# Semaphores of a finished stage are cleared in front of the next block, without a barrier of their own

## The chip, the cores and the metric

The kernel runs on one core of a Trainium2 chip. The metric is the device time of one execution in microseconds; the time before is the median of three executions.

## The reference, cut to what matters

Four transformer-like layers work on x of 4 x 512 x 512 (f32). Each adds an attention part and a feed-forward part of the normed rows to x:

```python
x = x + _L0_attn_ref(layernorm(x), ...) + _L0_ffn_ref(...)   # linear attention with a memory; routed LoRA
x = x + _L1_attn_ref(layernorm(x))      + _L1_ffn_ref(...)   # autocorrelation; LoRA
x = x + _L2_attn_ref(layernorm(x), ...) + _L2_ffn_ref(...)   # causal attention, 32 heads; clustered linear
x = x + _L3_attn_ref(layernorm(x), ...) + _L3_ffn_ref(...)   # causal attention, 32 heads; 16 routed experts
```

The change touches none of this arithmetic, only what stands between the stages.

## The kernel before

The program is ten stages, one after the other: `layer0`, `layer1`, `project` (layer 2), `attend`, `finish2`, `project` (layer 3), `place`, `experts`, `attend`, `finish3`. Each stage is one block, in which the five engines run programs of their own, in step by counting semaphores; each batch of 512 rows is handled as four tiles of 128 x 512. Stages pass their data through DRAM and through SBUF tiles that are loaded ahead for the next stage. A block ends in a drain of each engine and a barrier of all engines. After it, as the stage's ExitStack closes, `give_back` clears the stage's semaphores on GpSimd and puts up a second barrier (L44), so that no engine enters the next stage before the clearing is done. `adopt` passes the semaphores of tiles loaded ahead to the stage that uses them, so that each stage gives back once.

Of the kernel before, what the change touches and what calls it, by code (L numbers as in the profile page):

```python
# [25 lines left out]
class Semaphores:  # L26
# [10 lines left out]
    def adopt(self, other):  # L37
        self.held += other.held
        other.held = []

    def give_back(self):
        if self.held:
            self.nc.clear_and_free_semaphores(self.held)
            self.nc.all_engine_barrier()  # L44

class Chain:
# [107 lines left out]
def layer0(nc, x_in, x_out, following, wq, bq, zb, mt, wo, wb, bb, wr, la, lb, sel, ident_d):  # L155

    with ExitStack() as ctx:
# [93 lines left out]
        def drains(b, stage, t=NT - 1):  # L251
            return b * DRAINS + stage * NT + t + 1

        block = ctx.enter_context(nc.Block())

        @block.sync
        def _(sp):
# [426 lines left out]
def layer1(nc, x_in, x_out, front, following):  # L684

    with ExitStack() as ctx:
# [77 lines left out]
        y_stored = sem("y_stored")  # L764
        PAIRED = (0, 2, 1, 3)
        NFW = 7
        block = ctx.enter_context(nc.Block())

        @block.sync
        def _(sp):  # L770
# [557 lines left out]
def project(nc, tag, nk, scratch, front, entry=None, gate=None, xn_d=None, router=None, shared=None):  # L1328
# [10 lines left out]
    with ExitStack() as ctx:  # L1339
# [112 lines left out]
        def bank(kind, b, c):  # L1452
            return pT[:, place[kind, b, c] % 2]

        block = ctx.enter_context(nc.Block())

        @block.sync
        def _(sp):
# [390 lines left out]
def attend(nc, tag, nk, entry, o_d, following=None, select=False):  # L1849
# [9 lines left out]
    with ExitStack() as ctx:  # L1859
# [53 lines left out]
        NL = entry.NL  # L1913
        SCALE = HD ** -0.5

        block = ctx.enter_context(nc.Block())
        o_g = o_d.rearrange("b p t g m -> b g p t m")

        def store_o(sp, i, one, g):
# [369 lines left out]
def finish2(nc, x_out, front, following, shared):  # L2289

    with ExitStack() as ctx:
# [23 lines left out]
        xb_ready = sem("xb_ready")  # L2315
        y_ready = sem("y_ready")
        y_stored = [sem("y_stored_even"), sem("y_stored_odd")]
        block = ctx.enter_context(nc.Block())

        @block.sync  # L2320
        def _(sp):
# [74 lines left out]
def attention_scratch(nc, tag, nk):  # L2396

    kw = NG * nk * HD
    xt_d = nc.dram_tensor(tag + "xt", (NB, P, KC, S), F32).ap()
    q_d = nc.dram_tensor(tag + "q", (NB, KC, 2, 2, GW, S), F32).ap()  # L2400
    k_d = nc.dram_tensor(tag + "k", (NB, 2, kw // P, P // (nk * HD), nk * HD, S), F32).ap()
    v_d = nc.dram_tensor(tag + "v", (NB, NG, P, NT * nk * VW), F32).ap()
    o_d = nc.dram_tensor(tag + "o", (NB, P, NT, NG, GW), F32).ap()
    return (xt_d, q_d, k_d, v_d), o_d
# [59 lines left out]
def finish3(nc, final, routed, ys_d, x_out):  # L2464
# [3 lines left out]
    with ExitStack() as ctx:  # L2468
# [32 lines left out]
        y_psum = sem("y_psum")  # L2501
        y_ready = sem("y_ready")
        stored = [sem("stored_even"), sem("stored_odd")]
        block = ctx.enter_context(nc.Block())
        NU = KC + 1

# [127 lines left out]
def place(nc, keep, places, tri, le, kx, tid, weights, shared):  # L2634
# [4 lines left out]
    with ExitStack() as ctx:  # L2639
# [45 lines left out]
        expert_ready = sem("expert_ready")  # L2685
        tok_psum = sem("tok_psum")
        token_ready = sem("token_ready")
        block = ctx.enter_context(nc.Block())
        chosen = CHOSEN[:].rearrange("p b t e -> p (b t) e")
        gates = GATES[:].rearrange("p b t e -> p (b t) e")  # L2690

# [121 lines left out]
def experts(nc, weights, places, xn_d, ys_d, ident_d, entry):  # L2813
# [4 lines left out]
    with ExitStack() as ctx:  # L2818
# [35 lines left out]
        y_ready = sem("y_ready")  # L2854
        stored = [sem("stored_even"), sem("stored_odd")]
        ys_v = ys_d.rearrange("(k p) d -> k p d", p=P)
        block = ctx.enter_context(nc.Block())

# [316 lines left out]
def build(nc, x, out, arrays):  # L3176

    x1, x2, x3 = (nc.dram_tensor(f"x{n}", (NB, S, D), F32).ap() for n in (1, 2, 3))
    wqkv2, cos2, sin2, asg, cidx, wo2, w2, b2, mq2, mk2, pick2, ident2 = arrays[2]
    (wqkv3, cos3, sin3, wo3, wr, rsel, rb, rbias, ws, eb3, w12, w3, b12, tri, le, kx, tid, mq3, mk3, pick3,  # L3180
     ident3) = arrays[3]

    with ExitStack() as rows_held:
        with ExitStack() as spectra_held:
            spectra = Spectra(spectra_held, nc, x1, *arrays[1], side="right")
            layer0(nc, x, x1, spectra, *arrays[0])
            rows2 = Rows(rows_held, nc, "c_", x2, wqkv2, cos2, sin2, ident2, side="left")
            layer1(nc, x1, x2, spectra, rows2)

        scratch2, o2 = attention_scratch(nc, "c_", 1)  # L3190
        sel = nc.dram_tensor("c_sel", (D,), F32).ap()
        entry_held, finish_held = ExitStack(), ExitStack()
        entry = Entry(entry_held, nc, "d_", 1, scratch2, (ident2, mq2, mk2, pick2), 4, side="right")
        project(nc, "c_", 1, scratch2, rows2, entry=entry, gate=(asg, cidx, sel))
    front = Finish2(finish_held, nc, x2, scratch2[0], sel, o2, wo2, w2, b2, ident2)
    attend(nc, "d_", 1, entry, o2, following=front, select=True)
    entry_held.close()

    scratch3, o3 = attention_scratch(nc, "f_", GH)
    hs = nc.dram_tensor("s_hs", (NB, P, 2, S), F32).ap()  # L3200
    shared_held, rows_held, weights_held = ExitStack(), ExitStack(), ExitStack()
    shared = Shared(shared_held, nc, scratch3[0], ws, hs, (wr, rsel, rb, rbias), side="right")
    rows3 = Rows(rows_held, nc, "f_", x3, wqkv3, cos3, sin3, ident3, side="right")
    finish2(nc, x3, front, rows3, shared)
    finish_held.close()

    xn = nc.dram_tensor("f_xn", (NB * S, D), F32).ap()
    ys = nc.dram_tensor("j_ys", (NBLK * P, D), F32).ap()
    with ExitStack() as ctx:
        def sb(name, shape, dt=F32):  # L3210
            return ctx.enter_context(nc.sbuf_tensor("l_" + name, shape, dt))

        GATES = sb("GATES", [P, NB, NT, NE3])
        CHOSEN = sb("CHOSEN", [P, NB, NT, NE3])
        SLOT = sb("SLOT", [P, TOPK, TT], I32)
        GATE = sb("GATE", [P, TOPK, TT])
        TOKEN = sb("TOKEN", [P, NBX], I32)
        EXPERT = sb("EXPERT", [1, NBX], I32)
        project(nc, "f_", GH, scratch3, rows3, xn_d=xn, router=(GATES, CHOSEN), shared=shared)
        rows_held.close()  # L3220
        with weights_held:
            weights = Experts(weights_held, nc, w12, w3, b12)
            place(nc, (GATES, CHOSEN), (SLOT, GATE, TOKEN, EXPERT), tri, le, kx, tid, weights, shared)
            shared_held.close()
            entry = Entry(ctx, nc, "g_", GH, scratch3, (ident3, mq3, mk3, pick3), 2, side="right")
            experts(nc, weights, (TOKEN, EXPERT), xn, ys, ident3, entry)
        final = Final(ctx, nc, x3, hs, o3, wo3, ws, eb3, ident3)
        attend(nc, "g_", GH, entry, o3, following=final)
        finish3(nc, final, (GATES, SLOT, GATE), ys, out)

# [19 lines left out]
```

## Time and profile before

| what | us |
|---|---|
| device time, median of three (lowest) | 2208.52 (2206.51) |
| profiled execution: its own time | 2206.43 |
| profiled execution: span of the trace | 2204.7 |
| TensorE matmuls busy | 2052.6 (93% of the span) |
| VectorE busy | 1160.8 (53%) |
| ScalarE busy | 719.3 (33%) |
| GpSimd busy | 418.3 (19%) |

```text
span 2204.7 us, 30295 instructions
## 1 busy us (share of the span) xinstructions
PE 2052.6 (93%) x9701; PEld 1195.9 (54%) x9702; DVE 1160.8 (53%) x3018; ACT 719.3 (33%) x1202; POOL 418.3 (19%) x612
## 2 busy tenths in 40 slices
PE   7999999898879699999989899995999899999899
PEld 4444444455545366666544444443666577777644
DVE  1446365688747477777501255423333667676433
ACT  1111111244512155655610122210233355555510
POOL 1000000122326122222321122202443100000050
PEclk9999999999989799999999999997999799999999
DMA  7030110121137757776753345379544477777582
GB/s 292 0 119 0 58 54 4 58 90 58 58 113 176 167 93 122 126 124 120 158 213 126 113 135 185 116 236 276 153 146 140 78 129 128 129 129 128 139 282 91
DMA packets 144868, 278.90 MB, mean 126 GB/s; under 512 B 56973, under 2 KB 67349, under 8 KB 131894
## 3 DMA queue, kind: packets, MB, share of 16 engines
q1 hardware_dynamic: 129942, 233.36, 41.9%
q0 software_dynamic: 6560, 21.50, 3.7%
q10 hardware_dynamic: 8272, 22.88, 3.0%
q8 instruction: 48, 0.79, 0.2%
q14 instruction: 46, 0.38, 0.1%
HBM read 188.22 MB, written 85.26 MB: 124 GB/s over the span
## 5 line engine op out<-in xcount | busy, mean ns | idle before, releaser
L2017 ACT ACTIVATE g_PT<-g_pS 128x1024 f32<-128x1024 f32 (+1 forms) x192 | 165.9, 882 | 128.6 <-PE g_pS L2150 125.9
L2017 ACT ACTIVATE d_PT<-d_pS 128x1024 f32<-128x1024 f32 (+1 forms) x192 | 163.4, 881 | 121.3 <-PE d_pS L2147 119.3
L2069 DVE CUSTOM_DVE_ANT_0 g_MS<-g_pX,g_MASK 128x512 f32<-128x512 f32 (+1 forms) x256 | 152.5, 623 | 91.8 <-PE g_pX L2131 86.7
L2069 DVE CUSTOM_DVE_ANT_0 d_MS<-d_pX,d_MASK 128x512 f32<-128x512 f32 (+1 forms) x256 | 152.8, 623 | 74.0 <-PE d_pX L2131 70.3
L1816 PE MATMUL f_pA<-f_W,f_XT 128*128 128x512 f32 x384 | 175.8, 600 | 5.9 <-PEq L44 5.9
L2131 PE MATMUL d_pX<-d_KS,d_QS 96*128 96x256 f32 (+3 forms) x512 | 159.6, 377 | 22.9 <-DVEq L2061 14.4
L2131 PE MATMUL g_pX<-g_KS,g_QS 96*128 96x256 f32 (+3 forms) x512 | 162.4, 383 | 6.8 <-DVEq L2061 4.4
L2044 POOL TENSOR_SCALAR_AFFINE_SELECT d_PT<-d_PT 128x512 f32<-128x512 f32 x128 | 81.3, 637 | 279.3 <-ACT d_PT L2017 279.3
L2147 PE MATMUL g_pS<-g_QS,g_KS 104*128 104x256 f32 (+3 forms) x512 | 132.2, 337 | 2.1 <-ACT g_PT L2017 1.8
L2131 PEld LDWEIGHTS d_pX<-d_KS,d_QS 96*128 96x128 f32 x512 | 84.9, 196 | 66.3 <-DVE d_MX L2069 29.6
L496 PE MATMUL a_pO<-a_MW,a_SG 128*128 128x512 f32 x256 | 119.8, 604 | 0.0
L471 PE MATMUL a_pQ<-a_XT,a_WQ 128*128 128x512 f32 x256 | 115.6, 594 | 0.0
L2147 PE MATMUL d_pS<-d_QS,d_KS 104*128 104x256 f32 (+3 forms) x512 | 110.0, 326 | 2.7 <-ACT d_PT L2017 2.6
L1816 PEld LDWEIGHTS f_pA<-f_W,f_XT 128*128 128x128 f32 x384 | 69.5, 192 | 77.6 <-issue 77.6
L1816 PE MATMUL c_pA<-c_W,c_XT 128*128 128x512 f32 (+1 forms) x256 | 99.6, 529 | 8.8 <-PEq L44 8.8
L2131 PEld LDWEIGHTS g_pX<-g_KS,g_QS 96*128 96x128 f32 x512 | 85.3, 197 | 39.5 <-DVE g_MX L2069 16.9
L2981 PE MATMUL j_pU<-m_W,j_XT 128*128 x392 | 98.7, 396 | 3.0 <-issue 3.0
L403 DVE SCALAR_TENSOR_TENSOR a_XR<-a_pO,a_RD,a_XR 128x512 f32<-128x512 f32 x128 | 92.1, 746 | 12.3 <-PE a_pO L496 8.8
L2981 PEld LDWEIGHTS j_pU<-m_W,j_XT 128*128 128x128 f32 x392 | 71.6, 192 | 44.9 <-issue 36.8
L2147 PEld LDWEIGHTS g_pS<-g_QS,g_KS 104*128 104x128 f32 x512 | 90.3, 192 | 8.0 <-ACT g_PT L2017 3.1
L2150 PE MATMUL g_pS<-g_MB,g_identb 128*128 128x128 f32 (+2 forms) x352 | 90.2, 256 | 0.0
L311 ACT ACTIVATE a_RL<-a_pQ,a_BQ 128x512 f32<-128x512 f32 x32 | 22.0, 687 | 206.4 <-PE a_pQ L471 206.4
(389 smaller groups left out, 3616.0 us busy)
## 6 DMA issues: line engine op xcount, KB each, us to landing
d_QS<-c_q SPq DMA_DIRECT2D x64, 256.0 KB, 4.4
d_KS<-c_k SPq DMA_DIRECT2D x128, 128.0 KB, 5.6
g_QS<-f_q SPq DMA_DIRECT2D x64, 256.0 KB, 4.4
g_KS<-f_k SPq DMA_DIRECT2D x128, 128.0 KB, 5.5
m_W<-in_w SPq DMA_DIRECT2D x12, 1024.0 KB, 15.1
j_ys<-j_Y SPq DMA_DIRECT2D x48, 256.0 KB, 3.2
f_v<-f_V SPq DMA_DIRECT2D x4, 1088.0 KB, 4.6
g_V<-f_v SPq DMA_DIRECT2D x32, 136.0 KB, 2.7
```

Source lines behind the costliest of these rows:

```text
L311: act.activation(RL[:, h % 2], pQ[:, 0], ACT.Relu, bias=BQ[:, h:h + 1]).then_inc(relu_ready, 1)
L403: dve.scalar_tensor_tensor(X[:, t], pO[:, t], RD[:, h % 2, t:t + 1], X[:, t], ALU.mult, ALU.add).then_inc(drained, 1)
L471: ins = pe.matmul(pQ[:, 0], WQ[:, c, h * P:(h + 1) * P], XT[:, c], start=(c == 0), stop=(c == KC - 1))
L496: pe.matmul(pO[:, t], SG[:, h % NSG, t * P:(t + 1) * P], MW[:, h], start=True, stop=True).then_inc(out_psum, 1)
L1816: ins = pe.matmul(pA[:, t % 2, m, 0:width], XT[b % 2][:, c, t * P:(t + 1) * P], W[:, c, at:at + width], start=(c == 0), stop=(c == KC - 1))
L2017: act.activation(PT[i % 2][:, heads[0]:heads[-1] + 1, OFF[j]:OFF[j] + N], scores_of(u), ACT.Exp, scale=SCALE).then_inc(exp_ready, 1)
L2044: pool.affine_select(diagonal, diagonal, [[0, GH], [1, P]], ALU.is_ge, 0.0, base=0, channel_multiplier=-1).then_inc(kept, 1)
L2069: dve.tensor_tensor_reduce(MS[:, u, 0:N], maxima_of(i * TOPS, u)[:, 0], MASK[:, S - N:S], 1.0, -BIG, ALU.add, ALU.max, MX[:, t, h:h + 1]). ...
L2131: ins = pe.matmul(out[:, e], QS[i][0:SM - 2 * GH, h, t * P:N], KS[i][0:SM - 2 * GH, h, 0:N], start=(e == 0), stop=not masked)
L2147: ins = pe.matmul(out[:, f], KS[i][:, heads[f], j * P:(j + 1) * P], QS[i][:, heads[f], j * P:S], start=(f == e), stop=select and f == e + ...
L2150: ins = pe.matmul(out[:, e:e + together, 0:P], identb[:], MB[:, 1].unsqueeze(1).to_broadcast([P, together, P]), start=False, stop=True)
L2981: ins = pe.matmul(pU[:, i % 2, 0:2 * P], XT[i % 2][:, c], W12[:, bass.ds(e, 1), c].rearrange("p e m -> p (e m)"), start=(c == 0), stop=(c ...
```

## The change

`give_back` only notes the semaphores as spent. A new function, `retire`, clears what is noted; it is called in front of each stage's block, and once more at the program's end, there with a barrier. Eight of the ten blocks are opened with `no_gpsimd_drain=True`; those of `experts` and `finish3`, in which GpSimd issues indirect transfers, are opened as before.

```diff
+    spent = []
+
     def give_back(self):
-        if self.held:
-            self.nc.clear_and_free_semaphores(self.held)
-            self.nc.all_engine_barrier()
+        Semaphores.spent += self.held
+        self.held = []
+
+    @staticmethod
+    def retire(nc):
+
+        if Semaphores.spent:
+            nc.clear_and_free_semaphores(Semaphores.spent)
+            Semaphores.spent = []
...
-        block = ctx.enter_context(nc.Block())
+        Semaphores.retire(nc)
+        block = ctx.enter_context(nc.Block(no_gpsimd_drain=True))
...
+        Semaphores.retire(nc)
         block = ctx.enter_context(nc.Block())
         NU = KC + 1
...
         finish3(nc, final, (GATES, SLOT, GATE), ys, out)
+    Semaphores.retire(nc)
+    nc.all_engine_barrier()
```

The middle form stands in front of eight blocks, the form after it in front of the two others.

## Rows read from the trace of the kernel before

**Rows 1.** One line (L157), the end of the first block: engine, operation, count, ns, start us

```profile
L157 POOLq EVENT_SEMAPHORE  x2: 17/17/17, 413.9 to 413.9; - x2
L157 POOLq DRAIN  x1: 1564/1564/1564, 379.3 to 379.3; - x1
...
L157 SPq COMPARE_BRANCH  x1: 33/33/33, 413.7 to 413.7; - x1
...
L157 PEldq EVENT_SEMAPHORE  x1: 51/51/51, 414.0 to 414.0; - x1
```

**Rows 2.** One line (L44), the ten barriers after clearing: first and last start us

```profile
L44 PEldq DRAIN  x10: 13/13/13, 414.1 to 2204.1; - x10
L44 POOLq DRAIN  x10: 34/40/40, 414.5 to 2204.5; - x10
...
L44 PEldq EVENT_SEMAPHORE  x10: 51/51/51, 414.7 to 2204.7; - x10
```

**Rows 3.** Timeline of the second stage's start: start us, us, engine, line, operation

```profile
414.77 0.36 SPq L774 DMA_DIRECT2D b_XR<-x  x1
```

More of the change, by code:

```diff
@@ L766, in layer1 @@
         NFW = 7
-        block = ctx.enter_context(nc.Block())
+        Semaphores.retire(nc)
+        block = ctx.enter_context(nc.Block(no_gpsimd_drain=True))
         @block.sync
@@ L1453, in bank @@
             return pT[:, place[kind, b, c] % 2]
-        block = ctx.enter_context(nc.Block())
+        Semaphores.retire(nc)
+        block = ctx.enter_context(nc.Block(no_gpsimd_drain=True))
         @block.sync
@@ L1914, in attend @@
         SCALE = HD ** -0.5
-        block = ctx.enter_context(nc.Block())
+        Semaphores.retire(nc)
+        block = ctx.enter_context(nc.Block(no_gpsimd_drain=True))
         o_g = o_d.rearrange("b p t g m -> b g p t m")
@@ L2317, in finish2 @@
         y_stored = [sem("y_stored_even"), sem("y_stored_odd")]
-        block = ctx.enter_context(nc.Block())
+        Semaphores.retire(nc)
+        block = ctx.enter_context(nc.Block(no_gpsimd_drain=True))
         @block.sync
@@ L2503, in finish3 @@
         stored = [sem("stored_even"), sem("stored_odd")]
+        Semaphores.retire(nc)
         block = ctx.enter_context(nc.Block())
@@ L2687, in place @@
         token_ready = sem("token_ready")
-        block = ctx.enter_context(nc.Block())
+        Semaphores.retire(nc)
+        block = ctx.enter_context(nc.Block(no_gpsimd_drain=True))
         chosen = CHOSEN[:].rearrange("p b t e -> p (b t) e")
@@ L2856, in experts @@
         ys_v = ys_d.rearrange("(k p) d -> k p d", p=P)
+        Semaphores.retire(nc)
         block = ctx.enter_context(nc.Block())
@@ L3229, in build @@
         finish3(nc, final, (GATES, SLOT, GATE), ys, out)
+    Semaphores.retire(nc)
+    nc.all_engine_barrier()
 def kernel(**inputs):
```

## The prediction

> The change acts at ten stage ends, not inside the stages. At the first of them the block's own barrier lets TensorE and GpSimd through at 414.0 us, and it ends when SyncE, the last one in, has seen its store land (it branches at 413.7) [rows 1]. Then every engine goes through the barrier of the semaphore clearing: TensorE's queue drains at 414.1, GpSimd, which clears first, only at 414.5, and the engines are let out at 414.7 [rows 2]; the next stage's first work starts at 414.77 [rows 3]. So 0.7 us lie here between two barriers in which no engine works, and all of it is on the path, since nothing overlaps a barrier.
>
> The change takes nine of these ten second barriers away; the tenth stays at the end of the program. The other crossings cost alike, for instance from 622.0 to 622.8 us in the second. Nine times about 0.7 us is 6.3 us. Two things take some back. The clearing itself stays, about 0.4 us on GpSimd (413.9 to 414.5 less a barrier's handshake), and it now delays GpSimd's first work alone; only a stage that opens on a GpSimd result, such as the one that gathers rows, keeps that delay, so there 0.3 us is gained and not 0.7. And an engine still has to branch to its next program. I take 0.5 us off for both.
>
> The drain that goes with the no-drain blocks is worth nothing by these rows: GpSimd's lasted 1.56 us, but from 379.3 us, and was over 33 us before SyncE came [rows 1]. The waits for stores, several us at each stage end, stay.
>
> The strongest way to the other side: with the stages started at other distances, transfers or TensorE's granted clock fall less well, as in the slices of the page where the clock reads 0.7 instead of 0.9, and if that took hold of five more slices of 55 us the kernel would take about 2260 us.
>
> The sum is 2208.5 less 5.8, which is 2202.7 us; as the before's lower runs lie at 2206.5, I say 2202 us, range 2196 to 2208. Chances: faster by over 2% 0.01, within 2% 0.98, slower by over 2% 0.01.

## The result and the profile after

| | before | after |
|---|---|---|
| device time, median us | 2207.95 (8 runs) | 2201.17 (8 runs) |
| profiled execution, its span | 2204.7 | 2198.6 |
| TensorE matmuls busy | 2052.6 | 2055.2 |

The ratio to before is 0.9966, 95% interval [0.9952, 0.9979]: by the medians 6.8 us less, by the ratio 7.5 us, with 4.6 and 10.6 us at the ends of the interval. Two single executions, one of the kernel before (2633.93 us) and one of an experiment below (3252.93 us), were disturbed, and the ratios leave them out.

The end of the first block in the changed kernel, where before it had the lines of [rows 1] (line L165: engine, operation, count, ns min/median/max, first and last start us):

```profile
L165 PEldq EVENT_SEMAPHORE  x2: 51/51/51, 409.1 to 414.5; - x2
...
L165 POOLq EVENT_SEMAPHORE  x2: 17/17/17, 414.4 to 414.5; - x2
...
L165 SPq COMPARE_BRANCH  x1: 33/33/33, 414.1 to 414.1; - x1
```

GpSimd's drain is gone from this end, and each engine has two semaphore instructions, one as it arrives (TensorE at 409.1) and one to be let out (414.5). From SyncE's branch to the exit it takes 0.40 us, a little more than the 0.32 us of before (413.66 to 413.99).

The second barrier of [rows 2] is left at the end of the program alone (L3247); the clearing (L51) now has no barrier behind it at the nine other places:

```profile
L51 POOLq DRAIN  x28: 49/66/126, 414.6 to 2197.8; - x28
L51 POOLq EVENT_SEMAPHORE_RANGE_CLEAR  x28: 44/68/291, 414.7 to 2198.2; - x28
```

```profile
L3247 PEldq DRAIN  x1: 13/13/13, 2197.5 to 2197.5; - x1
L3247 POOLq DRAIN  x1: 85/85/85, 2198.3 to 2198.3; - x1
...
L3247 PEldq EVENT_SEMAPHORE  x1: 51/51/51, 2198.5 to 2198.5; - x1
```

The clearing of the kernel before, in the same columns:

```profile
L43 POOLq DRAIN  x21: 53/80/126, 414.0 to 2204.3; - x21
L43 POOLq EVENT_SEMAPHORE_RANGE_CLEAR  x21: 46/109/291, 414.2 to 2204.4; - x21
```

A clear covers a range of numbers. As semaphores are now given back only after the next stage has taken its own, a stage's numbers seem to lie in more pieces: all kernels of this study that give them back late have 28 clears for one turn of clearing, and all that give them back at once have 21.

The first work of the second stage, which before started at 414.77 [rows 3], by the timeline of the changed kernel (start us, us, engine, line, operation, idle before it and what ended that):

```profile
414.62 0.36 SPq L784 DMA_DIRECT2D b_XR<-x  x1
414.67 0.49 DVE L932 TENSOR_SCALAR b_BL<-b_BL,b_CF 128x512 f32<-128x512 f32 x1 [4.86 <-PEq L165]
415.09 0.10 POOL L1111 MEMSET c_HALF<- 128x4 f32 x1 [33.89 <-POOLq L165]
```

SyncE and VectorE go ahead 0.1 to 0.2 us after the block's barrier; GpSimd, which clears meanwhile, comes at 415.09, about 0.45 us behind them. Reading each stage end like this, from the branch of the engine that arrives last to the next stage's first work, gives, by the times of the traces:

| stage end | before, us | after, us |
|---|---|---|
| `layer0` | 1.11 | 0.48 |
| `layer1` | 1.24 | 0.46 |
| `project` (layer 2) | 1.06 | 0.48 |
| `attend` (layer 2) | 1.18 | 0.49 |
| `finish2` | 1.02 | 0.46 |
| `place` | 1.44 | 0.49 |
| `experts` | 1.07 | 0.38 |
| `attend` (layer 3) | 1.31 | 0.48 |
| sum of the eight | 9.43 | 3.72 |

Eight crossings give 5.7 us, 0.71 us each. The ninth, the end of the second `project`, cannot be read in this way, as no branch of its last engine is recorded. It earned next to nothing. Its second barrier let the engines out at 1468.3 us, but the next stage's first work, a matmul, waited for the landing of a load (`s_XT`) that was issued at 1457.2 us, before the stage end. The line is from the timeline of the kernel before:

```profile
1469.48 1.22 PE L1218 MATMUL i_pH<-s_XT,s_WS 128*128 128x512 f32 x1 [4.15 <-DMA s_XT<-f_xt]
```

and the same in the changed kernel, where the load was issued at 1454.3 us:

```profile
1466.41 1.22 PE L1228 MATMUL i_pH<-s_XT,s_WS 128*128 128x512 f32 x1 [4.00 <-DMA s_XT<-f_xt]
```

From issue to matmul it took 12.3 us before and 12.1 us after. At the program's end the clearing is longer, as it has three pieces in place of two: from SyncE's last branch to the end of the span it took 1.06 us before and 1.57 us after, 0.5 us more. The spans differ by 6.1 us; eight crossings less the 0.5 us are 5.2 us. The other 0.9 us are the net of larger moves of single stages. Here is what each stage took from barrier exit to barrier exit, less the crossing in front of it where that can be read, so that the second barrier is not in these numbers, and how long TensorE was busy in it at the half level of its granted clock (1.2 of 2.4 GHz):

| stage | before, us | after, us | TensorE busy at the half level, before and after, us |
|---|---|---|---|
| `project` (layer 2) | 132.2 | 131.0 | 8.6 and 9.4 |
| `attend` (layer 2) | 354.3 | 356.7 | 20.3 and 26.6 |
| `finish2` | 130.3 | 129.1 | 5.5 and 3.4 |
| `attend` (layer 3) | 373.2 | 372.5 | 22.9 and 21.0 |
| `layer0`, ahead of any crossing | 414.0 | 414.5 | 23.9 and 23.9 |

The other five moved by 0.6 us or less each. In `project`, 1.9 us of the 9.4 belong to two matmuls at its end; at its start TensorE worked 8.6 us at the half level before and 7.5 after. Over the whole span TensorE was busy at the half level for 102.1 us before and 107.6 us after, which fits its busy time, 2.6 us longer after the change. The longest move is that of the `attend` of layer 2. Its start, in the view of busy times by stretch (bounds us; length, then busy us and count of PE, PEld, DVE, ACT, POOL; granted clock, DMA share, GB/s), in the kernel before and in the changed kernel:

```profile
756.50:779.60 23.10, 20.22 (x51) 11.69 (x52) 15.58 (x45) 1.61 (x2) 0.00 (x0) 0.50 0.62 94
779.60:781.60 2.00, 1.79 (x9) 1.29 (x8) 1.84 (x5) 1.37 (x2) 0.28 (x1) 0.99 0.00 0
```

```profile
753.70:779.80 26.10, 23.18 (x58) 14.04 (x59) 17.52 (x50) 3.10 (x4) 0.65 (x1) 0.50 0.55 84
779.80:781.80 2.00, 1.79 (x8) 1.02 (x8) 1.89 (x9) 1.51 (x2) 0.13 (x1) 0.99 0.26 32
```

TensorE's first matmul came 2.7 us earlier after the change, but the granted clock rose at the same time. The changed kernel has one more stretch at the half level near the end of this stage, 3.4 us from 1097.3 us. `finish2` went the other way: with the crossing into it, from barrier exit to barrier exit, it took 131.5 us before and 129.6 us after. Its start, in the same view, in the kernel before:

```profile
1110.00:1112.00 2.00, 0.00 (x0) 0.00 (x0) 0.00 (x0) 0.00 (x0) 0.21 (x2) 0.68 0.00 0
1112.00:1114.00 2.00, 1.90 (x9) 1.69 (x10) 0.00 (x0) 0.60 (x1) 2.00 (x2) 0.50 0.56 131
1114.00:1116.00 2.00, 2.00 (x10) 1.84 (x10) 0.00 (x0) 1.32 (x3) 2.00 (x3) 0.50 0.98 404
1116.00:1118.00 2.00, 2.00 (x4) 0.76 (x3) 0.00 (x0) 0.48 (x1) 0.84 (x1) 0.61 0.96 345
```

and in the changed kernel:

```profile
1109.70:1111.70 2.00, 0.74 (x4) 0.77 (x5) 0.00 (x0) 0.00 (x0) 0.45 (x2) 0.81 0.16 16
1111.70:1113.70 2.00, 2.00 (x11) 1.63 (x10) 0.00 (x0) 1.19 (x2) 2.00 (x2) 0.50 0.83 266
1113.70:1115.70 2.00, 2.00 (x8) 1.30 (x8) 0.00 (x0) 1.20 (x2) 2.00 (x3) 0.84 0.89 334
```

TensorE stood idle for 4.75 us before its first matmul there, and for 3.94 us after the change. In both its granted clock is then at the half level. Before, it works at that level from 1112.10 to about 1117.6 us (0.61 in the last stretch is 0.78 of it at the half level), 5.5 us. After, it is from 1110.96 to about 1114.3 us (0.84 is 0.32 of the stretch), 3.4 us. Some 2.1 us less at half speed is about 1 us less time, as an estimate from these rows.

### The profile page after: what moved, and what is told of

Read it like the earlier page. It is cut to its first block and busy times, and to the rows that moved or that the text cites. A ratio compares the mean times of both kernels' runs of the same rounds, so it can differ in the third digit from the quotient of the medians.

```text
span 2198.6 us, 30234 instructions
## 1 busy us (share of the span) xinstructions
PE 2055.2 (93%) x9701; PEld 1195.8 (54%) x9702; DVE 1160.3 (53%) x3018; ACT 719.4 (33%) x1202; POOL 417.0 (19%) x612
## 5 line engine op out<-in xcount | busy, mean ns | idle before, releaser
L412 DVE SCALAR_TENSOR_TENSOR a_XR<-a_pO,a_RD,a_XR 128x512 f32<-128x512 f32 x128 | 92.1, 747 | 12.3 <-PE a_pO L505 8.8
```

What stands on the lines that cost most here:

```text
L412: dve.scalar_tensor_tensor(X[:, t], pO[:, t], RD[:, h % 2, t:t + 1], X[:, t], ALU.mult, ALU.add).then_inc(drained, 1)
```

## The experiments

Each run comes with runs of the kernel before on the same chip; the medians of those were 2209.06 us in the first four experiments and 2208.24 us in the last two. The theory is that the gain is the nine second barriers and the clearing that stood in front of them. The rivals are the drain that was dropped, and, within the crossing, the handshake of the barrier alone.

### The drain alone

```diff
-        block = ctx.enter_context(nc.Block())
+        block = ctx.enter_context(nc.Block(no_gpsimd_drain=True))
```

in six places that open the same eight blocks (`project` and `attend` are opened twice), on the kernel before.

> The kernel before, with only the second half of the change: the eight blocks without indirect transfers end without GpSimd's drain; clearing and its barrier stay where they were. Theory (the time came from the second barrier, not from the drain): in the kernel before GpSimd's drain was over long before the last engine reached the block's barrier at every one of these ends, so the ratio to before is 1.000, between 0.9985 and 1.0015, and the crossings (last engine's branch to the next stage's first work) stay at 1.0 to 1.4 us. Rival (the drain was on the path, or the no-drain block ends in a cheaper barrier): crossings shrink by 0.2 us or more each and the kernel lands 2 to 7 us below before, at 2201 to 2206 us.

Measured: 2209.09 us, ratio 1.0007 [0.9988, 1.0026]. The block's end took the new form, and its exit comes 0.4 us after SyncE's branch:

```profile
L157 PEldq EVENT_SEMAPHORE  x2: 51/51/51, 408.0 to 413.4; - x2
...
L157 SPq COMPARE_BRANCH  x1: 33/33/33, 413.0 to 413.0; - x1
```

and the next stage's first work comes at 414.16 us, 1.19 us after the branch (1.11 before). The drain earned nothing that can be seen in the time. The crossings went past the expected 1.4 us: they took 1.07 to 1.50 us, and the eight together 10.5 us in place of 9.4. At five ends of the new form the exit came 0.40 to 0.42 us after the last branch, in place of 0.32 to 0.34, and at two ends (`project` of layer 2 and `finish2`) 0.69 and 0.68 us. So by the crossings this half of the change costs a little.

### The clearing alone

```diff
-        block = ctx.enter_context(nc.Block(no_gpsimd_drain=True))
+        block = ctx.enter_context(nc.Block())
```

in the six places, eight blocks, of the changed kernel.

> The changed kernel, with the plain block ends of before: only the clearing is put in front of the next block and its barrier taken away. Theory: the whole gain comes from this half, so about 6.5 us below before, ratio 0.997, crossings of about 0.5 us as in the changed kernel. Rival (the drain half earned a share): 2 to 6 us slower than the changed kernel, ratio 0.998 to 1.000.

Measured: 2200.19 us, ratio 0.9954 [0.9933, 0.9975]. The whole gain is there. The crossings took 0.38 to 0.41 us, 0.40 on average, in place of 0.47 in the changed kernel: against the kernel before they are 0.78 us shorter and not 0.71. The times of the two kernels without second barriers (2200.19 and 2201.17 us) are too near to tell this apart. `finish2` with its crossing took 129.6 us here too.

### The barrier back, ahead of the clearing

```diff
-    def retire(nc):
+    def retire(nc, final=False):
 
         if Semaphores.spent:
+            if not final:
+                nc.all_engine_barrier()
             nc.clear_and_free_semaphores(Semaphores.spent)
...
-    Semaphores.retire(nc)
+    Semaphores.retire(nc, final=True)
     nc.all_engine_barrier()
```

> The changed kernel with a barrier of all engines put back at each of the nine crossings, but ahead of the clearing, so that the engines wait for the handshake and not for the clearing. Theory A (the 0.7 us of a crossing is about 0.4 us of clearing on GpSimd that all the others wait for, and about 0.3 us of handshake): crossings of about 0.8 us, the kernel 2 to 3 us above the changed one and 3.5 to 4.5 us below before, ratio 0.998. Theory B (the barrier itself costs it all and the clearing hides in it): crossings back at 1.0 to 1.4 us, time back at that of before, ratio 1.000.

Measured: 2208.48 us, ratio 1.0001 [0.9979, 1.0023]. The crossings, by theory A 0.8 us, are 0.71 to 0.81 us at six of the eight ends, but 1.10 and 1.07 us at two (`project` of layer 2 and `finish2`), where already the block's own barrier let the engines out 0.3 us later than elsewhere. Their mean is 0.86 us, between the 1.18 of before and the 0.47 of after. The sum of the eight is 3.2 us above the changed kernel, so the crossings stand with theory A. The time does not: it is where theory B put it, 7.3 us above the changed kernel by the medians, though its interval just reaches the 0.998 of theory A. The profiled execution shows where some more went. Barrier exit to barrier exit, the `attend` of layer 3 took 382.9 us in it, with TensorE busy at the half level of its clock for 39.9 us, against 374.3 us with 22.9 before and 372.8 us with 21.0 after; and `layer0`, which lies ahead of every crossing, took 417.8 us against 414.0 and 414.5. That is one execution, and its own time, 2217.09 us, is the highest of the ten runs. So of the 7.3 us the crossings account for 3.2, and the cause of the rest stays open. The time decides nothing between A and B; the next experiments price the two parts apart.

### Ten more barriers at each stage end

```diff
             self.nc.clear_and_free_semaphores(self.held)
-            self.nc.all_engine_barrier()
+            for _ in range(11):
+                self.nc.all_engine_barrier()
```

on the kernel before.

> The kernel before with ten further barriers after each of its ten second barriers, a hundred in all, nothing else changed; this prices one barrier without clearing. Theory A (0.3 us of handshake, the rest of the crossing is clearing): 25 to 30 us above before, about 2235 us, ratio 1.012. Theory B (a barrier costs the whole 0.7 us): about 70 us above, 2278 us, ratio 1.032.

Measured: 2240.43 us, ratio 1.0151 [1.0101, 1.0201]. A hundred more barriers cost 31.4 us by the medians (22 to 44 us by the interval), 0.31 us each; the span grew by 32.9 us. At the first stage end the profile shows the eleven barriers in a row:

```profile
L45 PEldq DRAIN  x11: 8/8/13, 410.6 to 414.6; - x11
L45 POOLq DRAIN  x11: 34/34/101, 410.9 to 414.5; - x11
...
L45 PEldq EVENT_SEMAPHORE  x11: 51/51/51, 411.1 to 414.8; - x11
```

From the first release at 411.1 to the eleventh at 414.8 it is 3.7 us for ten, 0.37 us each. The time is a little above the 25 to 30 us of theory A and far from the 70 us of theory B: a handshake is nearly half of the 0.7 us that a crossing lost.

### Clearing six times over, in the path

```diff
             self.nc.clear_and_free_semaphores(self.held)
+            for i in range(5):
+                self.nc.clear_and_free_semaphores([self.nc.alloc_semaphore(f"{self.tag}again{i}_{j}")
+                                                   for j in range(len(self.held))])
             self.nc.all_engine_barrier()
```

> The kernel before, with each stage's clearing done six times over ahead of its second barrier (five times more, on semaphores taken anew and given back at once); nothing else changed. In the trace of before the ten clearings hold GpSimd for about 5.7 us in all (from its exit from the block's barrier to its drain for the second one). Theory (all engines wait for the clearing): five times that, 25 to 30 us above before, about 2236 us, ratio 1.012 to 1.014. Rival (a crossing is made of the barrier's handshake, and the clearing hides in it): under 5 us above before.

Measured: 2232.35 us, ratio 1.0101 [1.0070, 1.0131], 24.1 us above before by the medians. That is 0.48 us for each of the 50 extra turns, just under the expected 25 to 30 us. By the traces the clearings took 31.5 us in all, from GpSimd's exit from the block's barrier to the end of the last clear, and 5.8 us in the kernel before, so 0.51 us for an extra turn. The rival (under 5 us) is out. The second barrier of the first stage end shows who waits for whom:

```profile
L47 PEldq DRAIN  x10: 13/13/13, 414.0 to 2230.2; - x10
L47 POOLq DRAIN  x10: 40/40/40, 416.7 to 2232.6; - x10
...
L47 PEldq EVENT_SEMAPHORE  x10: 51/51/51, 416.9 to 2232.8; - x10
```

TensorE is at the barrier at 414.0 us, GpSimd at 416.7, and TensorE gets out at 416.9.

### Clearing six times over, where the change puts it

The same five extra turns, in `retire` of the changed kernel.

> The changed kernel, with each clearing done six times over in the place that the change gives it. Only GpSimd is held up, by 2 to 4 us more at each stage's start; at the program's end the clearing stands in front of the last barrier, so its five extra turns (5 x about 1 us) are on the path there. Theory (at most stage starts no engine waits for GpSimd; experts, whose gathers it issues, is the exception): 5 us at the end and up to 4 us in experts and finish3, so 5 to 10 us above the changed kernel, about 2208 us. Rival (the clearing stays on the path through GpSimd, so moving it earned nothing and the whole gain was the handshake): 25 to 30 us above the changed kernel, about 2229 us.

Measured: 2211.63 us, ratio to before 1.0013 [1.0000, 1.0026]; that is about 10 us above the changed kernel (1.0013 against 0.9966), at the upper end of the theory's 5 to 10 us, and 7.6 us by the spans (2206.2 against 2198.6). Barrier exit to barrier exit, `project` and `attend` of layer 2, `finish2`, the second `project` and `finish3` took within 0.3 us of what they take in the changed kernel (`place` 0.6 us more), though GpSimd started late in each. `experts` took 203.1 us in place of 199.4, and the program's end 2.7 us more, not the expected 5; `layer0`, which no clearing precedes, was 3.1 us shorter in this execution. The start of `experts`, by the timeline:

```profile
1513.86 0.34 SPq L2882 DMA_DIRECT2D j_ident<-in_ident  x1
...
1519.72 0.09 POOL L2909 MEMSET j_HOLD<- 1x3 f32 x1 [21.70 <-issue]
...
1520.61 1.21 POOL L2906 DMA_INDIRECT j_X<-f_xn,j_IX  x1 [0.28 <-issue]
```

and the same start in the changed kernel:

```profile
1515.19 0.34 SPq L2879 DMA_DIRECT2D j_ident<-in_ident  x1
...
1516.09 0.09 POOL L2906 MEMSET j_HOLD<- 1x3 f32 x1 [17.94 <-issue]
...
1516.97 1.21 POOL L2903 DMA_INDIRECT j_X<-f_xn,j_IX  x1 [0.28 <-issue]
```

With the extra turns the first gather is issued 6.75 us after SyncE's first work, and without them 1.78 us. The first expert matmul follows the gather by 16.1 us (at 1536.7) in one and by 16.2 us (at 1533.2) in the other. So in `experts` the clearing is on the path through GpSimd. At the five other starts it is not, as the theory had it; in `layer1` (1.7 us) and in the `attend` of layer 3 (2.3 us) the profiled execution was longer, which one execution can't tell from scatter: the latter took 372.8 to 382.9 us in five profiled executions of kernels without extra turns and without the ten more barriers.

## Why the prediction was right, and which of its terms were off

The prediction gave 2202 us, range 2196 to 2208; the median is 2201.17 us, 6.8 us below before, ratio 0.9966 [0.9952, 0.9979]. Its sum of terms was a gain of 5.8 us; the 0.7 us beyond that only leaned on lower executions of the kernel before. The main cause is the one it named: at the stage ends all engines stood through a second barrier with the semaphore clearing in front of it, and this time is gone. From the last engine's branch to the next stage's first work it was 1.0 to 1.4 us and is now 0.38 to 0.49 us, 0.71 us less on average at the eight ends that can be read. With only the clearing and its barrier changed, and GpSimd's drain left in, the kernel took 2200.19 us (ratio 0.9954), the whole gain.

**About 0.7 us per crossing, nine times, all of it on the path.** Right in size, 0.71 us, but it holds for eight ends and not for nine. At the end of the second `project` the second barrier let the engines out at 1468.3 us, but the next stage's first matmul still waited, until 1469.5 us, for the landing of a load issued at 1457.2 us. From the load's issue to that matmul it took 12.3 us before and 12.1 us after, so this barrier overlapped a wait and earned 0.2 us at most. The runs also say what a crossing is made of. A hundred barriers more cost 31.4 us, 0.31 us each, and fifty clearings more ahead of the second barrier cost 24.1 us, 0.48 us each. Together that is 0.8 us, and from the first barrier's release to the second's the trace of the kernel before has 0.78 us on average. The prediction's 0.4 us for a clearing took a handshake off a stretch (413.9 to 414.5 us) that had none in it. A run with the barrier put back ahead of the clearing was meant to show this split in the time and did not (2208.48 us, interval of the ratio 0.9979 to 1.0023); only its crossings, 0.86 us on average, lie between the 1.18 of before and the 0.47 of after. They account for 3.2 of the 7.3 us that this run took more than the changed kernel; the rest stays open.

**The dropped drain of GpSimd is worth nothing.** Right by the time: with that half of the change alone the kernel took 2209.09 us beside 2209.06 for before, ratio 1.0007 [0.9988, 1.0026]. GpSimd's drain was over 5 us or more before the last engine came. By the crossings it costs a little: a block end without the drain let the engines out 0.40 us after the last branch and one with it 0.33 us, so that with the drains left in the crossings shrank by 0.78 us each and not by 0.71.

**The clearing now delays GpSimd alone, and keeps 0.3 us of the gain only where a stage opens on GpSimd.** Right in kind. With the clearing done six times over in its new place, five stages did not change by more than 0.3 us, while `experts`, which opens with a gather issued by GpSimd, became 3.7 us longer. The same clearing cost all engines 0.48 us behind a barrier and cost these five stages nothing without one. The Trainium skill, "Trainium Architecture — The Big Picture", section "What this means for kernel authors", states that the engines are independent processors, and that a matmul does not block a copy on another engine unless a semaphore is put between them. With that rule the traces agree.

**The two deductions, 0.5 us together.** About right as a sum, but made of other things. For a stage that opens on a gather the prediction kept 0.3 of the 0.7 us. From SyncE's branch to the first gather it took 2.33 us before (1518.2 to 1520.53) and 2.28 us after (1514.7 to 1516.97), a gain of 0.05 us. The prediction counted the clearing as unchanged, but it grew, from 21 ranges to 28; at this start it is five ranges in place of four. In the time of the stage this loss cannot be seen: `experts` with its crossing was 0.9 us shorter after the change, as from the gather to the first expert matmul it takes 14.8 to 17.2 us from one profile to another. The branch to the next program costs nothing that changed: the first work comes 0.07 us after the release in both kernels. The program's end, which the prediction did not have, became 0.5 us longer.

**What it left out: the clock, both ways.** Its only word on TensorE's clock was that it might fall less well. It fell better in one stage and worse in another. In `finish2` TensorE worked at the half level (0.50) for 3.4 us in place of 5.5, and the stage less the crossing in front of it took 129.1 us in place of 130.3. In the `attend` of layer 2 it worked at the half level for 26.6 us in place of 20.3, and that stage took 356.7 us in place of 354.3. Other stages moved by up to 1.3 us. The net of all this was 0.9 us of gain in the profiled executions, so the spans differ by 6.1 us where the eight crossings less the longer end make 5.2. That the moves nearly cancel is luck, and no term of the prediction stands for it. In `finish2` the link holds over all eight profiles: less its crossing the stage took 130.3 to 130.7 us in the three in which TensorE worked at the half level for 5.5 to 6.0 us, and 129.0 to 129.2 us in the five with 3.0 to 3.4 us. It is not the length of the idle time that decides, since two of these five have the longest: with ten more barriers TensorE was idle for 8.3 us, its clock fell 7.1 us before the first matmul and rose 3.1 us after it; in the kernel before it was idle for 4.75 us, the clock fell 1.4 us before the first matmul and rose 5.5 us after it. What sets the moment of the rise stays open, and no run changed the clock alone: that it sets the length of these stages is a reading of the profiles.

**The way to a slower kernel**, starts of stages that fall less well for transfers or the clock, did not come as a whole, but it is what happened to the `attend` of layer 2. Also, in single profiled executions of this study the `attend` of layer 3 took from 372.8 us at a mean granted clock of 0.97 to 382.9 us at 0.94. The price that the prediction gave it was low by its own numbers: 275 us of work at 0.7 in place of 0.9 of the clock would be stretched by about 79 us, not by 50.

## What to carry to other kernels

Where all engines meet at a barrier, look at what a single engine does between two barriers: everybody pays for it. Here housekeeping of 0.48 us and a second handshake of 0.31 us stood at each of nine stage ends, and doing the housekeeping after the barrier, on the engine that has slack at a stage's start, took both away. Look for the stage that opens on that engine, since there the work stays on the path, and for the stage that opens on a load still under way, since there the barrier cost nothing. Expect little in all: these crossings were 0.3% of this kernel.

## What the runs showed of the hardware

- A barrier of all five engines cost 0.31 us by a hundred extra ones (0.37 us from release to release in a row of ten at one stage end), though each drain and semaphore instruction in it is shown with 7 to 101 ns.
- A clear of a range of semaphores was shown with 44 to 291 ns, and a drain of 49 to 126 ns stands in front of each one; so the number of ranges counts, not only that of semaphores.
- A block end without GpSimd's drain let the engines out 0.40 us after the last engine's branch, one with it 0.33 us. At two ends in each of three profiles it took 0.63 to 0.69 us, with either form; why stays open.
- In `finish2`, entered after 4 to 5 us without a matmul, TensorE worked at the half level of its clock (1.2 GHz) for 5.5 us before and 3.4 us after the change, with a crossing 0.7 us shorter. TensorE's first matmul in the `attend` of layer 2 came 2.7 us earlier after the change, while the clock rose at the same time (779.6 and 779.8 us), and the stage took 2.4 us longer less its crossing. So a shift of the stages by a few us or less can move the time of a stage by 1 to 2 us more, either way.
